# First stage of a fused projection kernel: two 128-column steps and three of 256, with the order of the work set anew

**Profile.** One profiled execution on the slowest core, in us unless ns is written; L12 is line 12 of the kernel. 1 busy time (PEld: TensorE's weight loads), 2 busy tenths in 40 slices (PEclk: granted clock), 3 DMA queues, 4 the chain that ended last, 5 costly groups with the idle time before them and its releaser, 6 DMA issues.

```text
span 1583.8 us, 22689 instructions
## 1 busy us (share of the span) xinstructions
PE 1479.4 (93%) x8946; PEld 837.4 (53%) x8946; DVE 962.7 (61%) x1581; ACT 527.0 (33%) x831; POOL 377.2 (24%) x537
## 2 busy tenths in 40 slices
PE   0558999999999999999999999999999999999998
PEld 0447888885555555555555554444444444444443
DVE  2998989116454545545464539956566666666661
ACT  1765432233434434353534332222222222222220
POOL 2045755421111211112111111111212122222211
PEclk9769999999999999999999999999999999999999
DMA  9989798928485766767676831412222222222220
GB/s 292 371 317 373 290 354 319 374 77 295 181 299 191 266 219 226 257 227 259 216 251 211 275 135 60 148 39 87 94 81 87 81 87 84 96 99 91 95 74 26
DMA packets 82426, 301.12 MB, mean 190 GB/s; under 512 B 18649, under 2 KB 22443, under 8 KB 62992
## 3 DMA queue, kind: packets, MB, share of 16 engines
q1 hardware_dynamic: 51344, 188.26, 34.2%
q10 hardware_dynamic: 14768, 70.13, 12.1%
q0 software_dynamic: 16208, 41.29, 7.2%
HBM read 226.05 MB, written 73.18 MB: 189 GB/s over the span
## 4 chain that ended last, share of the span: by engine, by line
PE 80%; DVE 7%; DMA 5%; issue 4%; ACT 3%; DVEq 1%; ACTq 0%; POOL 0%; SPq 0%
PE acc L1468 34%; PE tr L1533 18%; PE acc L1533 14%; PE acc L1452 5%; PE tr L1361 4%; PE g_ps L1381 2%; DMA vt<-in_x 2%; ACT xf L727 2%; DVE v_nat L1050 1%; DMA wq_sb<-in_wq 1%; DVE half L1050 1%; PE misc L1390 1%; DMA vt<-in_wq 1%; PE tr L1539 1%; DVE xt L1021 1%
## 5 line engine op out<-in xcount | busy, mean ns | idle before, releaser
L1468 PE MATMUL acc<-vt,xt 128*128 128x512 f16 x2304 | 524.3, 379 | 0.0
L1468 PEld LDWEIGHTS acc<-vt,xt 128*128 128x128 f16 x2304 | 222.4, 98 | 233.5
L588 POOL TENSOR_TENSOR out_sb<-out_sb,v_inv 128x512 f32<-128x512 f32 (+1 forms) x88 | 91.9, 1044 | 585.7 <-ACT out_sb L801 585.6
L1050 DVE SCALAR_TENSOR_TENSOR v_nat<-wq_sb,coef,v_nat 128x1024 f32<-128x1024 int32 x166 | 207.6, 1284 | 2.3 <-DMA wq_sb<-in_wq 2.2
L1021 DVE TENSOR_TENSOR xt<-tr,xt 128x512 f16<-128x512 f32 x104 | 71.0, 690 | 177.1 <-ACT xt L734 177.1
L689 POOL TENSOR_TENSOR xt<-xt,v_inv 128x512 f32<-128x512 f32 x55 | 69.7, 1267 | 391.2 <-ACT xt L963 390.8
L1533 PE MATMUL tr<-vt,wq_sb 128*128 128x512 f16 x672 | 149.6, 379 | 0.8 <-issue 0.8
L1533 PE MATMUL acc<-half,wq_sb 128*128 128x512 f16 x672 | 149.6, 379 | 0.0
L1452 PE MATMUL acc<-vt,half 128*128 128x256 f16 x1152 | 130.0, 273 | 0.6 <-ACT out_sb L801 0.5
L1452 PEld LDWEIGHTS acc<-vt,half 128*128 128x128 f16 x1152 | 112.4, 98 | 14.6 <-ACT out_sb L801 1.2
L801 ACT ACTIVATE out_sb<-acc,x_sc 128x512 f32<-128x512 f32 (+1 forms) x80 | 48.0, 599 | 202.5 <-PE acc L1473 123.7
(11 more groups left out here) (203 smaller groups left out, 1902.0 us busy)
## 6 DMA issues: line engine op xcount, KB each, us to landing
wq_sb<-in_wq SPq DMA_DIRECT2D x128, 512.0 KB, 5.4
wq_sb<-in_wq SPq DMA_DIRECT2D x38, 1024.0 KB, 7.2
x_nat<-in_x ACTq DMA_DIRECT2D x27, 1024.0 KB, 7.2
xt_parts<-xt ACTq DMA_DIRECT2D x26, 1024.0 KB
wq_sb<-xt_parts SPq DMA_DIRECT2D x42, 512.0 KB, 4.2
vt<-in_wq SPq DMA_DIRECT2D x16, 1024.0 KB, 9.1
out<-out_sb POOLq DMA_DIRECT2D x56, 256.0 KB, 3.1
out<-xt POOLq DMA_DIRECT2D x55, 256.0 KB, 2.8
```

The costliest lines, as they stand in the source:

```text
L588: pool.tensor_tensor(own, own, v_inv[:, cols], ALU.mult).then_inc(out_ready, 1)
L1050: dve.scalar_tensor_tensor(dst, whole, coef[:, 0, a:a + 1], dst, ALU.mult, ALU.add).then_inc(wq_used, 1)
L1468: pe.matmul(bank[:], xt[:, slot, px, k, :], v_columns(half, pv, k, col, TILE), start=(k == 0 and s == 0), stop=False)
```

**Timings so far.**

| what | value |
|---|---|
| median of 3 runs | 1587.31 us |
| the profiled execution | 1585.45 us, span 1583.8 us |
| PE busy | 1479.4 us (93%) |
| DVE busy | 962.7 us (61%) |
| ACT busy | 527.0 us (33%) |
| POOL busy | 377.2 us (24%) |
| PE, tenths busy in slices 1 to 10 of 40 | 0558999999 |
| DVE, the same slices | 2998989116 |
| DMA, the same slices | 9989798928 |
| L1452, MATMUL acc<-vt,half, 128x256 | 1152 times, 130.0 us |

**Reference program.**

```python
# x: (8, 512, 2048) f32; wq: (8, 2048, 2048) int32; weight: (2048, 2048) f32
B_req, A_req = B[ids], A[ids]                       # rank 16, one adapter for each batch
x = x + einsum('bnr,bor->bno', einsum('bni,bri->bnr', x, B_req), A_req)
W = weight + einsum('i,ijk->jk', scale * wscale, wq.astype(f32)) + dot(scale, wzp)
b = bias + einsum('i,ij->j', scale * bscale, bq.astype(f32)) + dot(scale, wzp)
out = x + einsum('bsi,oi->bso', x, W) + b
```

**Patch.** The eight row groups of the first half are now taken in five steps, of 1, 1, 2, 2 and 2 row groups, so of 128, 128, 256, 256 and 256 columns. There are 40 output tiles in place of 32, the first 16 of them half as wide, with as many matmuls each. All places in the list (`X_AT`, `T_AT`, the `*_STEPS`, the start and distance of the tiles) have new values. The sorted list is made in the same way, the semaphore counts follow the new step ends, and the rest of the kernel is unchanged.

```diff
@@ -46,7 +47,9 @@
     TR_BANKS, ACC_BANKS = 4, 2
     GP = 256
     FIRST = 8
-    STEPS = HALF // GP
+    STEP_ROWS = (1, 1, 2, 2, 2)
+    STEPS = len(STEP_ROWS)
+    STEP_END = tuple(itertools.accumulate(STEP_ROWS))
     STACK = 6 * RANK + 3
     PAIRS = BLOCKS // 2
     EVACS = 5
@@ -223,18 +226,18 @@
 
 
         X_LOAD_AT, X_LAST_AT = 131, 152
-        TILE_FIRST_AT, TILE_EVERY, TILE_AFTER_STEP = -3.8, 3.87, 18.0
-        X_AT = (1.1, 3.9, 14.8, 20.6, 29.5, 37.7, 47.1, 61.1)
-        T_AT = (23.45, 29.45, 32.15, 34.45, 55.85, 60.55, 65.45, 74.55)
-        BIAS_STEPS = ((0.0, "offsets"), (7.7, "bias_column"))
-        B_STEPS = ((5.1, "b_abs"), (6.6, "b_scale"), (8.1, "b_turn"), (9.2, "b_lo"), (12.5, "b_out"), (3.7, "b_load"))
-        A_STEPS = ((9.5, "a_abs"), (13.1, "a_sum"), (15.0, "a_scale"), (16.6, "a_spread"), (17.8, "a_scaled"), (21.8, "a_hi"), (22.6, "a_lo"))
-        A_OUT_AT, B_MORE_AT = 130, 34.55
-        X_STEPS = ((0.5, "x_abs"), (4.0, "x_scale"), (7.85, "x_scaled"), (11.59, "x_turn"), (12.25, "x_lo"))
-        T_STEPS = ((0, "t"), (-0.08, "t_copy"), (-3.78, "t_parts"), (2.02, "tt"))
-        V_STEPS = ((0.1, "v_abs"), (0.3, "v_scale"), (2.7, "v_scaled"), (1.3, "v_parts"), (2.9, "v_turn"), (7.4, "v_lo"), (6.9, "v_spread"), (6.7, "v_rows"))
-        G_STEPS = ((12.2, "g"), (15.1, "g_parts"), (16.1, "stacks"))
-        TILE_STEPS = ((0, "tile"), (4.4, "evacuate"))
+        TILE_FIRST_AT, TILE_EVERY, TILE_AFTER_STEP = 52.78, 2.5, 27.14
+        X_AT = (1.7, 5.3, 11.9, 14.1, 30.6, 33.8, 43.2, 47.0)
+        T_AT = (23.35, 31.15, 36.95, 40.45, 51.25, 57.35, 62.25, 66.05)
+        BIAS_STEPS = ((0.0, "offsets"), (4.4, "bias_column"))
+        B_STEPS = ((1.8, "b_abs"), (5.1, "b_scale"), (4.6, "b_turn"), (9.2, "b_lo"), (11.3, "b_out"), (16.3, "b_load"))
+        A_STEPS = ((3.5, "a_abs"), (5.7, "a_sum"), (13.9, "a_scale"), (19.2, "a_spread"), (15.5, "a_scaled"), (23.4, "a_hi"), (25.3, "a_lo"))
+        A_OUT_AT, B_MORE_AT = 130, 40.55
+        X_STEPS = ((6.7, "x_abs"), (9.4, "x_scale"), (11.75, "x_scaled"), (14.59, "x_turn"), (15.95, "x_lo"))
+        T_STEPS = ((0, "t"), (0.22, "t_copy"), (-2.98, "t_parts"), (2.42, "tt"))
+        V_STEPS = ((0.1, "v_abs"), (0.4, "v_scale"), (3.9, "v_scaled"), (0.2, "v_parts"), (6.1, "v_turn"), (8.4, "v_lo"), (7.1, "v_spread"), (12.8, "v_rows"))
+        G_STEPS = ((16.51, "g"), (18.11, "g_parts"), (19.41, "stacks"))
+        TILE_STEPS = ((0, "tile"), (1.9, "evacuate"))
         KEEP_AT, KEEP_EVERY = 130, 2
 
         first_steps = []
@@ -254,11 +257,11 @@
         place(X_LOAD_AT, ((0, "x_load"),), FIRST)
         place(X_LAST_AT, X_STEPS, FIRST)
         for step in range(STEPS):
-            place(2 * (step + 1) * PIECES, G_STEPS, step)
+            place(STEP_END[step] * PIECES, G_STEPS, step)
         at = TILE_FIRST_AT
         for n in range(STEPS * FIRST):
             if n % FIRST == 0:
-                at = max(at, 2 * (n // FIRST + 1) * PIECES + TILE_AFTER_STEP)
+                at = max(at, STEP_END[n // FIRST] * PIECES + TILE_AFTER_STEP)
             place(at, TILE_STEPS, n)
             at += TILE_EVERY
         first_steps = [(kind, i) for _, kind, i in sorted(first_steps, key=lambda s: s[0])]
@@ -429,6 +432,11 @@
         def half_parts(c):
 
             return [g_half_parts[:, part, c * TILE:(c + 1) * TILE] for part in range(3)]
+
+        def step_at(step):
+
+            size = STEP_ROWS[step] * P
+            return STEP_END[step] * P - size, size
 
         def first_tile(n):
@@ -565,25 +573,26 @@
 
             def load_first_stacks(step):
 
-                cols = slice(step * GP, (step + 1) * GP)
-                pool.wait_ge(gb_out, 16 * 2 * (step + 1))
+                start, size = step_at(step)
+                cols = slice(start, start + size)
+                pool.wait_ge(gb_out, 16 * STEP_END[step])
                 for b in range(FB):
-                    to = slice(b * HALF + step * GP, b * HALF + (step + 1) * GP)
+                    to = slice(b * HALF + start, b * HALF + start + size)
                     pool.dma_start(g_st[6 * RANK:STACK, to], gb_dram[:, cols]).then_inc(gs_first[b], 16)
                 pool.wait_ge(g_ok, step + 1)
                 for b in range(FB):
-                    to = slice(b * HALF + step * GP, b * HALF + (step + 1) * GP)
+                    to = slice(b * HALF + start, b * HALF + start + size)
                     for row, part in enumerate(G_ROWS):
                         pool.dma_start(g_st[row * RANK:(row + 1) * RANK, to],
-                                       g_p[b * RANK:(b + 1) * RANK, part, :]).then_inc(gs_first[b], 16)
-                store_g(pool, step, cols, [g_p[:, n] for n in range(3)], g_first_out)
+                                       g_p[b * RANK:(b + 1) * RANK, part, 0:size]).then_inc(gs_first[b], 16)
+                store_g(pool, step, cols, [g_p[:, n, 0:size] for n in range(3)], g_first_out)
 
             def store_tile(dst, n, parity, cols):
 
                 own = out_sb[:, parity, 0:cols.stop - cols.start]
                 done = out_free[parity]
                 if n < MAIN_N0:
-                    own, done = out_quarters[:, n % 4], first_out[n % 4]
+                    own, done = out_quarters[:, n % 4, 0:cols.stop - cols.start], first_out[n % 4]
                 pool.wait_ge(acc_free, n + ACC_BANKS + 1)
                 pool.tensor_tensor(own, own, v_inv[:, cols], ALU.mult).then_inc(out_ready, 1)
                 pool.wait_ge(out_ready, n + 1)
@@ -788,7 +798,7 @@
 
                 act.wait_ge(tile_done, n + 2)
                 if n < MAIN_N0:
-                    own = out_quarters[:, n % 4]
+                    own = out_quarters[:, n % 4, 0:size]
                     if n >= 4:
                         act.wait_ge(first_out[n % 4], 16 * (n // 4))
                 else:
@@ -883,7 +893,7 @@
                 elif kind == "v_rows":
                     v_rows(i, i == 0)
                 elif kind == "evacuate":
-                    evacuate(i, i // 2, i % 2, x_sc[:, i % FIRST, 1:2], GP)
+                    evacuate(i, i // 2, i % 2, x_sc[:, i % FIRST, 1:2], step_at(i // FIRST)[1])
                 elif kind == "keep":
                     act.wait_ge(tt_ok, i + 1)
                     keep(slice(i, i + 1), xt_first[i], i, kept[i] if i < 2 else first_kept)
@@ -1191,7 +1201,8 @@
                         dve.wait_ge(g_first_out, 16 * G_STORES * i)
                         for b in range(FB):
                             dve.wait_ge(gs_first[b], 16 * (G_STORES + 1) * i)
-                    g_parts(i, g_ps[:, 0:GP], g_f, g_rest, [g_p[:, n] for n in range(3)])
+                    size = step_at(i)[1]
+                    g_parts(i, g_ps[:, 0:size], g_f[:, 0:size], g_rest[:, 0:size], [g_p[:, n, 0:size] for n in range(3)])
 
 
             def main():
@@ -1440,16 +1451,18 @@
                     g_ps_free(pe, "g", i)
                     if i == 0:
                         pe.wait_ge(a_lo, 1)
-                    g_product(a_first, vt0[:, i * GP // TILE, :, :, i * GP % TILE:i * GP % TILE + GP], GP, i, 2 * i + 2,
-                              first_group["v_turn", 2 * i + 1] + GROUPS)
+                    start, size = step_at(i)
+                    g_product(a_first, vt0[:, start // TILE, :, :, start % TILE:start % TILE + size], size, i, STEP_END[i],
+                              first_group["v_turn", STEP_END[i] - 1] + GROUPS)
                 elif kind == "tile":
 
                     step, q = first_tile(i)
-                    bank = acc[i % ACC_BANKS][:, 0:GP]
+                    start, size = step_at(step)
+                    bank = acc[i % ACC_BANKS][:, 0:size]
                     pe.wait_ge(acc_free, i + 1)
                     for k in range(KB):
                         for s, (px, pv) in enumerate(((0, 0), (0, 1), (1, 0))):
-                            pe.matmul(bank, xt_first[q][:, px, k, :], v_columns(0, pv, k, step * GP, GP),
+                            pe.matmul(bank, xt_first[q][:, px, k, :], v_columns(0, pv, k, start, size),
                                       start=(k == 0 and s == 0), stop=False)
 
                     for tile in {0: (), 1: (i - 1, i)}.get(q, (i,)):
@@ -1457,8 +1470,8 @@
                         if block_q % PER_BATCH == 0:
                             pe.wait_ge(gs_first[block_q // PER_BATCH], 16 * (G_STORES + 1) * (step + 1))
                         pe.wait_ge(tt_ok, block_q + 1)
-                        at = block_q // PER_BATCH * HALF + step * GP
-                        pe.matmul(acc[tile % ACC_BANKS][:, 0:GP], t_t[:, block_q, :], g_st[:, at:at + GP],
+                        at = block_q // PER_BATCH * HALF + start
+                        pe.matmul(acc[tile % ACC_BANKS][:, 0:size], t_t[:, block_q, :], g_st[:, at:at + size],
                                   start=False, stop=True).then_inc(tile_done, 1)
 
             def product_step(bank, slot, c, k):
```

(1 more changed line is left out.)

**Outcome.** The edit cost 0.63% of the run time.

The changed kernel takes 1597.97 us (median of 4 runs, 1597.33 to 1599.59) against 1587.60 us (4 runs, 1585.79 to 1587.98). The ratio is 1.0063, with a 95% interval of 1.0045 to 1.0080: about 10 us slower.

A forecast was written before the change was run, and what follows sets the result against it. The prediction took the last row group to set the first stage's end, with VectorE and TensorE both nearly full. Readying that group about 4 us earlier gave 1587.3 - 4 = 1583 us, with 1572 to 1593 in 8 of 10 cases.

The forecast's parts named there:

- VectorE waits less, and the last row group is ready 3 to 5 us earlier: First stage: turned data is waited for less; 3 to 5 us of VectorE and DMA gaps go, readying the last row group earlier.
- The end of the stage is set by the last row group: First stage: the last row group, scaled from 281.80 us and turned at 283.94, sets the end; the last tile starts at 347.69.
- The first tile moves little: First output tile on TensorE: its list place goes from 50.5 to 52.8, again just ahead of the third row group's turn.
- A tile of 128 columns costs half, and TensorE's work stays the same: Narrow tiles on TensorE: each should cost about half of 5.40 us, so TensorE's total work stays nearly the same.
- 1.5 tiles of work move to where TensorE is nearly full: TensorE's list: 1.5 full tiles (8 us) move from before the fourth turn to behind it.
- The tail keeps its length: Behind the last turn: three leftover 256-column tiles, one low-rank product and eight tiles, about 70 us as before.
- The way to the other side: TensorE late for turns, VectorE stalling in list order, last row group 6 us later: 1593 us; slower by over 0.2%: 0.21.

**Why the prediction was wrong.**

The forecast was 1583 us, 4 us faster; the kernel takes 1597.97 us, about 10 us slower.

The main cause, shown by a run: the first pass over the low-rank matrix A (`a_abs`, its absolute values) was moved in ScalarE's list from place 9.5 to 3.5, ahead of the scaling of the low-rank matrix B. A's load lands only at 48.1 us. ScalarE waits 9.55 us for it, and VectorE, whose list has the subtraction of the turned B ahead of further terms of V, waits 9.26 us. The first row group is then scaled at 79.03 us in place of 67.55 and the last at 291.31 in place of 281.80. With this pass and the sum behind it (`a_sum`, from 5.7 to 13.1) put back alone the changed kernel took 1592.58 us, 0.26% above the kernel before in place of 0.63%: 5.9 of the 10 us are gone; the first row group came 7.0 us earlier with it and the last 4.9. The same move made alone in the kernel before cost 12.9 us (1601.67 against 1588.82), more than in the changed kernel, since there the abs of B stood behind A as well and VectorE waited 21.00 us.

- **"VectorE waits less, and the last row group is ready 3 to 5 us earlier."** This is the step that failed. The row groups came 5.9 to 11.5 us late, the last one 9.5 us, and about half of that (4.9 us) goes with the wait for A in the opening, which the sum put at nothing. The reading looked at 160 to 280 us, where the kernel before is full, and carried the places of V and x over to it. It left out the opening, where the lists wait for loads, and where the new places of A and B act. VectorE's wait is made between 44.5 and 53.8 us. There was little room to give the time back, as VectorE was busy 38.59 and 37.70 of each 40 us from 80 to 160 us. Some of it came back for a while (the fifth row group was 5.9 us late) and was lost again.
- **"The end of the stage is set by the last row group."** True before, where TensorE turned it 0.04 us after its scaling, and not after: it was scaled by 293.40 us and turned at 296.38, behind a tile. The chain of waits of the changed kernel, followed back from its end, goes through the load of A and VectorE's list up to 163 us, and from 191.72 us to the end of the stage it lies on TensorE, which was busy 172.6 of the 174.0 us from 192 to 366. The late items cost their time before, while TensorE still had to wait for work.
- **"The first tile moves little."** Wrong: 143.49 us in place of 124.50. Its place in the list did move little (from 50.0, which the prediction gave as 50.5, to 52.8), but what stands ahead of it did not run at the old time. The wait for A is a third of this: with A put back the tile started at 137.32 us. With A moved or put back, TensorE had waited 10.2 us for GpSimd ahead of it. Place is order, not time.
- **"A tile of 128 columns costs half, and TensorE's work stays the same."** Right: 2.68 us against 5.24 us, and PE busy 1479.3 us against 1479.4. With the first two steps made one again, at 256 columns, the kernel took 1601.41 us, so the narrow tiles aren't the cause.
- **"1.5 tiles of work move to where TensorE is nearly full."** TensorE is busy 39.54 and 39.85 of each 40 us from 200 to 280 us (36.72 and 39.91 before), so it is full. Whether that has a price of its own isn't shown. With the first eight tiles moved earlier the first one started at 130.11 us, but the kernel took 1611.08 us, because the tile's evacuation held up ScalarE and with it the third row group (154.90 us in place of 143.82).
- **"The tail keeps its length."** Nearly. From the start of the last scaling to the start of the last tile it is 68.71 us in place of 65.89. The difference lies between the scaling and the turn, where one more tile now stands.
- **The way to the other side** that was named, TensorE late for the turns so that VectorE stalls, isn't the mechanism. TensorE was late for the last turn, but VectorE's waits between 160 and 292 us were for loads of V (10.4 us), for ScalarE's sums (3.0 us) and for a low-rank product (1.7 us), and none was for a turn. The stall that counts was in list order too, but from 44.5 us on, for ScalarE, which itself waited for a load.

About 3.8 us are left with the pass over A put back. They go along with an eighth row group 4.6 us late, a last turn 3.1 us later after its scaling and a first tile 12.8 us late, but no run isolates these, and the cause of this rest stays open.

**What to carry to other kernels.**

Where each engine works through one fixed list, read every move in the list against the time at which its input lands, in the opening above all: one early item that waits for a load stops all that is behind it, and what it stops on the next engine too. Follow the chain of waits of both kernels, as what the end hangs on can change: here it was the last row group before, and TensorE's own list after. Ask of every reordering whether it makes the work late that feeds the fullest engine; here a tile that started earlier was worth nothing, because its evacuation then stood ahead of the sums and the scaling of a row group. When many places change at once, put single ones back.

**What the runs showed that was not expected.**

Moving one group of items earlier made its own work earlier and the kernel slower: tiles from place 45.0 on started at 130.11 us in place of 143.49, and the kernel took 1.26% more than the kernel before in place of 0.63% (1611.08 us against 1590.64, and 1597.97 against 1587.60). And 128-column matmuls, each with its own weight load, ran at 56 ns apiece against 109 ns for 256 columns, so here the weight load set no floor above 56 ns.
